# A GNN's first attention layer: which tiles' masks one engine makes alone, and how many of the next head's masks stand ahead of a head's bank sums

**Profiler page.** The page is one execution under the profiler, slowest core; times in us unless marked ns, Lnnn a source line. Parts: engine busy times, 40 slices in busy tenths (PEclk is TensorE's granted clock), DMA queues, the critical chain, the costliest instruction groups (busy, mean ns, idle before and its releaser), DMA issues. The chain is left out here.

```text
span 1843.0 us, 52919 instructions
## 1 busy us (share of the span) xinstructions
PE 1582.5 (86%) x22195; PEld 1461.1 (79%) x22195; DVE 1363.3 (74%) x2292; ACT 1290.0 (70%) x2044; POOL 591.0 (32%) x394
## 2 busy tenths in 40 slices
PE   5699999995599994888888888866997999999995
PEld 2699999995488774777787778756997899999995
DVE  7888999971578874999989899876886444444545
ACT  1455699974455545999999999965775666666665
POOL 1898554411045544544454555103000000000000
PEclk8899999996799996999999999978998999999998
DMA  1100000000212226011101101101000000000002
GB/s 66 49 9 11 9 11 9 9 4 10 62 43 67 71 83 124 3 47 47 29 20 47 47 8 41 43 3 42 29 15 2 22 21 1 4 4 1 18 1 58
DMA packets 65090, 54.78 MB, mean 30 GB/s; under 512 B 16088, under 2 KB 58809, under 8 KB 64753
## 3 DMA queue, kind: packets, MB, share of 16 engines
q1 hardware_dynamic: 61527, 48.87, 9.6%
q0 software_dynamic: 3328, 2.56, 0.7%
HBM read 39.58 MB, written 11.83 MB: 28 GB/s over the span
## 5 line engine op out<-in xcount | busy, mean ns | idle before, releaser
L2819 PE MATMUL sage_acc<-sage_cr,sage_hl 128*128 128x448 f32 x1750 | 376.1, 370 | 10.8 <-DVE sage_hl L2935 10.8
L2819 PEld LDWEIGHTS sage_acc<-sage_cr,sage_hl 128*128 128x128 f32 x1750 | 324.2, 189 | 34.7 <-DVE sage_hl L2935 11.0
L2562 DVE TENSOR_TENSOR branch_mask<-branch_mask,k_C 128x3126 bf16<-128x3126 bf16 x168 | 308.8, 1875 | 56.9 <-ACT branch_mask L2531 56.6
L2615 PE MATMUL branch_acc<-z_room,branch_mask 128*128 128x102 bf16 (+1 forms) x5000 | 292.6, 212 | 48.2 <-DVE branch_mask L2557 29.4
L2845 ACT ACTIVATE sage_cr<-k_C 128x896 fp32r<-128x896 bf16 x250 | 235.1, 944 | 137.5 <-PE sage_acc L2819 132.8
L2615 PEld LDWEIGHTS branch_acc<-z_room,branch_mask 128*128 128x128 bf16 (+1 forms) x5000 | 251.5, 99 | 72.1 <-DVE branch_mask L2557 32.2
L2905 DVE CAST sage_cr<-k_C 128x896 fp32r<-128x896 bf16 x250 | 128.2, 513 | 197.4 <-PE sage_acc L2819 197.4
L490 POOL DMA_INDIRECT z_room<-records,e_rows x100 | 216.2, 2162 | 154.1 <-PE swp_pT L608 89.1
L2531 ACT ACTIVATE branch_mask<-z_room 128x3126 bf16<-128x3126 f32 x84 | 235.7, 2887 | 18.8 <-PE branch_acc L2615 11.8
L2531 ACT ACTIVATE branch_mask<-branch_row,z_room 128x3126 bf16<-128x3126 f32 x84 | 235.9, 2888 | 15.5 <-PE branch_acc L2615 15.5
L2603 PE MATMUL branch_acc<-z_room,k_C 128*128 128x51 bf16 x5000 | 169.3, 188 | 44.6 <-DVE z_room L2565 16.2
(11 more groups left out here) (344 smaller groups left out, 2838.6 us busy)
## 6 DMA issues: line engine op xcount, KB each, us to landing
l_v<-in_edge_attr SPq DMA_DIRECT2D x75, 96.0 KB, 1.9
z_room<-dst_row SPq DMA_DIRECT2D x12, 384.0 KB, 5.3
branch_row<-dst_row SPq DMA_DIRECT2D x12, 384.0 KB, 6.5
x<-l_x SPq DMA_DIRECT2D x10, 320.0 KB, 3.1
link<-table SPq DMA_DIRECT2D x8, 212.5 KB
z_room<-dst_row SPq DMA_DIRECT2D x4, 411.0 KB, 5.9
branch_row<-dst_row SPq DMA_DIRECT2D x4, 411.0 KB
z_room<-records,e_rows POOLq DMA_INDIRECT x100
```

Of the source, the lines that this page charges most:

```text
L2562: dve.tensor_tensor(at, at, k.C[:, s, 0:LIVE], ALU.min).then_inc(masked, 1)
L2615: ins = pe.matmul(block_of(h % 2, t)[0:wide.stop - wide.start], mask[:, slot(h, s), wide], v[:, s, 0:2, :, :].rearrange("p x r c -> p (x r ...
L2819: ins = pe.matmul(acc[:, bank, 0:hi - lo], hl[:, part, g % RING, :], cr[:, n % CR_SLOTS, lo - first:hi - first], start=g == 0 and part == ...
```

**Starting point.**

| | before |
|---|---|
| median of 3 runs | 1841.99 us (1836.32 to 1846.13) |
| profiled execution | 1844.78 us, its span 1843.0 us |
| PE / PEld busy | 1582.5 us (86%) / 1461.1 us (79%) |
| DVE busy | 1363.3 us (74%) |
| ACT busy | 1290.0 us (70%) |
| POOL busy | 591.0 us (32%) |
| window 904 to 966 us: PE, DVE, ACT busy | 52.19, 55.25, 57.65 us of 62.00 |

**Computes.**

```python
def gat_conv(x, src, dst, W, att_src, att_dst, bias, heads, out_c, concat):
    N = x.shape[0]
    xh = (x @ W).reshape(N, heads, out_c)
    a_src = jnp.sum(xh * att_src, axis=-1)
    a_dst = jnp.sum(xh * att_dst, axis=-1)
    alpha = a_src[src] + a_dst[dst]
    alpha = jax.nn.leaky_relu(alpha, 0.2)
    m = jax.ops.segment_max(alpha, dst, num_segments=N)
    e = jnp.exp(alpha - m[dst])
    s = jax.ops.segment_sum(e, dst, num_segments=N)
    coef = e / s[dst]
    msg = xh[src] * coef[:, :, None]
    out = jax.ops.segment_sum(msg, dst, num_segments=N)
    ...
    return out + bias

h = gat_conv(x, s, d, W1, att_src1, att_dst1, b1, heads=8, out_c=16, concat=True)   # the stage of the change
h = elu(h)
out = gat_conv(h, s, d, W2, att_src2, att_dst2, b2, heads=1, out_c=128, concat=False)
```

**Patch.** Every fifth tile from tile 4 on is made by VectorE alone (4, 9, 14, 19, 24: five a head) instead of every sixth from tile 2 on (2, 8, 14, 20: four a head). Three masks of the next head, not two, stand ahead of a head's sums in VectorE's order.

```diff
-PERIOD = 6
-DIRECT = 2
+PERIOD = 5
+DIRECT = 4
...
-        FIRST = 2
+        FIRST = 3
...
                         for s in range(FIRST, TILES):
                             masked_tile(e, h, s)
                         if more:
-                            masked_tile(1 - e, h + 1, 0)
-                            masked_tile(1 - e, h + 1, 1)
+                            for s in range(FIRST):
+                                masked_tile(1 - e, h + 1, s)
                         dve.wait_ge(tiles_done, h * TILES + 2 * TILES)
                         summed(e)
```

**Predicted.** ScalarE was taken to bound the stage: 20 rows, 56.4 us, plus a 7.6 us stall make 64.0 us a head against 63.4. With 0.6 to 1 us more over seven borders, some 5 us slower: 1847 us, range 1832 to 1859.

**Outcome.** New time over old: 1.0079, so slower.

The changed kernel took 1856.42 us (median of 7 runs, 1849.31 to 1859.60) against 1838.38 us for the kernel before (7 runs): a ratio of 1.0079, 95% interval 1.0061 to 1.0097. It is slower: the two medians lie 18.0 us apart, and the ratio, which has the interval, makes it some 14.5 us. The profiled execution has a span of 1854.6 us, 11.6 us more than before.

A forecast was written before the change was run, and what follows sets the result against it.

The forecast's parts named there:

- ScalarE paces the stage: Stage where the change acts: a head's 62.8 us is ScalarE's 21 raised rows, 59.2 us, plus its stall at the border.
- The row saved: ScalarE, each head: one raised row fewer, 2.8 us of its work removed.
- The stall at the border grows because the next row waits for tile 1 and the sums come later: Border between heads: ScalarE's next row, for tile 5, needs tile 1 finished, at 18.9 us; stall 7.6 us instead of 4.2.
- The start of the sums: VectorE at the border: sums start 10.8 us after tile 23's raised row ends; ScalarE has raised four rows by 11.3.
- VectorE falling behind ScalarE: VectorE's masks, mean 1875 ns above their median, fall behind ScalarE; time nears 1856 us; no separate chance given.
- a comparison of medians: One period: VectorE's four masked and one direct, 10.6 us, stay just under ScalarE's four raised rows, 11.3 us.
- The opposite way: Border: TensorE does more ahead of the sums, stall about 4 us, head some 60 us, kernel 1821 us; faster had 0.12.
- within 0.5%: Whole kernel: time within 0.5% of before, chance 0.65; some 5 us slower was expected.

**Why the prediction was right in its mechanism and short in its size.**

**The main cause.** The third mask of the next head, put ahead of the bank sums, delays the sums on VectorE, and with them the next head's first tiles, for which ScalarE, the engine that sets the pace, has to wait at the border between two heads. With the five direct masks of the change and only two first masks the kernel took 1831.27 us, a ratio of 0.9947 (0.9922 to 0.9971) to the kernel before, and 61.95 us a head; with the third mask, as changed, the ratio is 1.0079 (1.0061 to 1.0097) and a head takes 64.60 us. Before it was 62.78 us. So the new direct masks gave 0.83 us a head and the third first mask took 2.65, net 1.82 us, over seven borders 12.7 us. Of the 2.65 us some 2.2 are the mask itself: the sums start 0.4 us behind the end of ScalarE's fourth row with it, and 1.8 us ahead of that end without it. The rest lies between the end of the sums' reduction and ScalarE's next row, 5.23 us on average over the seven borders with the third mask and 4.68 without, where TensorE's 25 wide matmuls for tile 1 take 2.2 us instead of 1.8. The third mask alone, with the direct masks of before, made the kernel 1865.45 us, a ratio of 1.0140 (1.0110 to 1.0171) and 66.87 us a head; there it is tile 2's direct mask, which took 3.96 us at one border, where another mask takes 1.8. With direct masks at tiles 3, 8, 13, 18 and 23 the third mask cost 2.58 us a head, 63.88 against 61.30.

**ScalarE paces the stage: held.** The prediction took a head as ScalarE's raised rows and its stall at the border. Measured, 20 rows at 2.81 us and a stall of 8.43 us are 64.6 us. That VectorE's total does not set the pace is shown by the kernel with five direct masks at tiles 3 to 23 and two first masks: 61.30 us a head and 1830.82 us, a ratio of 0.9943 (0.9925 to 0.9962), with as many direct masks as the changed kernel. At that pace VectorE was busy for 61.37 of 62.00 us, in the changed kernel for 57.27, so VectorE's total is the next limit but not the one met here.

**The row saved: held.** ScalarE raises 20 rows a head instead of 21, and each is worth 2.8 us.

**The stall at the border grows because the next row waits for tile 1 and the sums come later: held, and mis-sized.** The prediction put the stall at 7.6 us; it was 8.43 us on average over the seven borders. Two parts of it can be told apart at one border. From the reduction's end to ScalarE's next row the prediction had 5.3 us, and 5.20 was measured. The start of the sums, which it put 0.5 us before the end of ScalarE's fourth row (10.8 against 11.3, though its terms of 1.8, 3.5 and 5.4 us add up to 10.7), came 0.38 us after it, 0.9 us later. This is the term that was short.

**Why the sums came later.** The prediction priced VectorE's masks by their median, about 1.8 us, and let VectorE follow ScalarE closely at the last tile. In the changed kernel the masks' mean was 1932 ns, and the last direct mask started 2.53 us behind tile 23's raised row, not 1.8. GpSimd, which reads SBUF beside VectorE, is the reason: with most of its work left out in the changed kernel the mean was 1795 ns and a head took 62.95 us instead of 64.60, while the same cut in the kernel before gave nothing (63.07 us a head against 62.78). Each of the two was run once; their heads took 62.5 to 63.2 us with the cut in the changed kernel, against 64.0 to 64.9 without. The prediction had named this branch, VectorE falling behind ScalarE and a time near 1856 us, but had not made it the likeliest case. Its reason for not doing so was a comparison of medians, 10.6 us of VectorE against 11.3 of ScalarE in a period; the masks' mean in the kernel before, 1875 ns, makes it 4 x 1.875 + 3.5 = 11.0, and leaves 0.3 us of slack in a period to catch up after a delay.

**A second, smaller part of the sum.** The prediction charged a head with 64.0 us against 63.4 before, by the same count, 0.6 us more, and wrote 0.6 to 1 us; measured were 1.82. Of the 1.2 us between, some 0.8 is the longer stall after the change. Some 0.3 is the stall before, taken as 4.2 us from one border, where the mean over the seven is 3.9. The row at 2.82 us and not 2.81 counts for nothing in the difference, but over 21 rows it makes 0.3 us, and with the stall it is why the count for the kernel before, 63.4 us, stood above the 62.8 us that the prediction itself had read.

**The opposite way: refuted.** That TensorE does more ahead of the sums and keeps its pace would have brought 60 us a head. TensorE did no more ahead of them. In its program it multiplies only the mask of tile 0, and of that the part that goes to banks of its own, before it waits for the sums; the masks of tiles 1 and 2 are of no use to it until then. Its idle time before the reduction's end grew from 4.06 to 5.18 us.

**The time and the chances.** The predicted 1847 us was 9 us too low, the range of 1832 to 1859 us held 1856.42, because it reached as far as the branch in which VectorE falls behind. The likeliest outcome named was "within 0.5%", at 0.65; what came was slower by over 0.5%, which had 0.23.

**What to carry to other kernels.**

Where an engine takes its work in program order, and others wait for one of its operations, ask of each piece ahead of that operation whether its consumer can start before the operation is done. Here a mask of 1.8 us that TensorE could not yet use cost 2.6 us a head. By the same argument the second mask ahead of the sums is of no use to TensorE either; a kernel with only one was not run. A kernel change that bundles a rebalancing with a reordering should be split before it is judged, as here the first half gained 0.5% and the second cost more than twice as much. When an engine is filled to within a few per cent of the pacing engine, price its work by means taken beside its neighbours, not by medians.

**What the runs showed of the hardware.**

TensorE's granted clock was at the lower of its two levels, 1.2 GHz and not 2.4, around its wait for the sums and behind it, and for different lengths of time. Five microseconds around the reduction's end (PE, PEld, DVE, ACT and POOL busy, clock, DMA share, GB/s), first in the changed kernel, then with the five direct masks and only two first masks:

```profile
913.00:918.00 5.00, 2.96 (x58) 2.97 (x59) 4.93 (x4) 0.00 (x0) 3.00 (x4) 0.50 0.02 6
```

```profile
906.00:911.00 5.00, 3.80 (x71) 3.81 (x72) 4.93 (x4) 0.15 (x1) 3.62 (x4) 0.66 0.11 39
```

By single microseconds the changed kernel's clock was 0.98 from 912 to 913 us, with TensorE idle since 909.86, and 0.50 from 913 to 919; it was back at 1.00 from 920. With two first masks it was 1.00 up to 907, 0.50 from 908 to 910 and 1.00 from 911. The 25 wide matmuls of tile 1 then took 2.31 and 1.87 us, against 1.40 us at 2.4 GHz, and this is most of the 0.57 us by which the stall at this border grew beyond the mask itself. The Trainium skill, TensorE: Matmul & The Clock Gate, section "What's actually happening", tells of two such levels, set by how busy the engine has recently been; both traces agree with it.

The length of the idle stretch alone does not decide how long these matmuls take. With direct masks at tiles 3 to 23 and two first masks they took 1.97 to 2.43 us at the seven borders, behind idle stretches of only 2.95 to 3.17 us; with the order of three first masks alone they took 1.42 to 2.44 us behind 7.5 to 8.2 us. One border of the former:

```profile
898.76 0.42 PE L2603 MATMUL branch_acc<-z_room,k_C 128*128 128x51 bf16 x10 [2.96 <-DVE z_room L2565]
...
900.86 2.40 PE L2615 MATMUL branch_acc<-z_room,branch_mask 128*128 128x102 bf16 x25
```

There the clock was still at 1.00 when TensorE took up work again and fell about a microsecond later. What sets the moment at which it falls was not separated.

VectorE and GpSimd slow each other. Beside VectorE's masks GpSimd's short operations took up to five times as long (3.79 against 0.75 us), and they stretched VectorE's masks from 1.79 to 2.15 us.
